# Second attention: probabilities times values as fp32 products on one fp32 copy of the turned probabilities

## The edit

The values are kept as one fp32 tensor, the turned probabilities are copied once as fp32, the even groups by ScalarE and the odd ones by VectorE, and each head is one fp32 product in place of three fp16 ones. The subtractions of VectorE (in both attentions), GpSimd's copies of the values and the filler products of TensorE ahead of three of the four groups are gone. TensorE's list of steps is written out for all 16 tiles in place of a loop.

```diff
-        v1h = sb("v1h", [P, T, NH, DH + 1], f16)
-        v1l = sb("v1l", [P, T, NH, DH + 1], f16)
+        v1 = sb("v1", [P, T, NH, DH + 1])
...
-        vch, vcl = take([2, NH, DH + 1], f16), take([2, NH, DH + 1], f16)
         pr1 = take([2, 4 * P])
-        pTh, pTl = take([2, 4 * P], f16), take([2, 4 * P], f16)
+        pT = take([2, 4 * P])
...
-            steps(pool, T, [(2, values), (0, add), (4, c_power), (3, later_keys)], peel=T)
+            steps(pool, T, [(0, add), (4, c_power), (3, later_keys)], peel=T)
...
             def attend(k):
                 pe.wait_ge(a_ptc, k.t + 1)
-                pe.wait_ge(a_vl, k.t + 1)
+                pe.wait_ge(a_vc, k.t + 1)
...
             def c_values(s):
                 def step(k):
-                    if s > 0:
-                        idle_products(1, bank(k.p)[:, NH * (DH + 1):BLK], gate_row[:, 0:BLK - NH * (DH + 1)])
-                    pe.wait_ge(c_tl, k.t * 4 + (s + 1))
+                    pe.wait_ge((c_tc, c_tl)[s % 2], k.t * 2 + s // 2 + 1)
                     if s == 0:
 
-                        pe.wait_ge(c_ql, min(T, k.t + 2) if isinstance(k.t, int) else k.t + 2)
-                        pe.wait_ge(c_vv, k.t + 1)
+                        pe.wait_ge(c_ql, min(T, k.t + 2))
                     for c in range(DC):
                         for par in range(2):
                             h = c * NBD + 2 * s + par
                             at = (2 * c + par) * P
-                            terms = ((pTh, vch), (pTh, vcl), (pTl, vch))
-                            for m, (a, v) in enumerate(terms):
-                                last = mm(bank(k.p)[:, h * (DH + 1):(h + 1) * (DH + 1)],
-                                          a[:, s % 2, at:at + P], v[:, k.p, h, :],
-                                          start=(m == 0), stop=(m == len(terms) - 1))
+                            last = mm(bank(k.p)[:, h * (DH + 1):(h + 1) * (DH + 1)],
+                                      pT[:, s % 2, at:at + P], v1[:, k.t, h, :], start=True, stop=True)
                     last.then_inc(c_v, 1)
...
-            steps(pe, T, stages)
+            steps(pe, T, stages, peel=T)
...
-                    act.copy(pTh[:, s % 2, :], bank(2 + s % 2)).then_inc(c_tc, 1)
+                    act.copy(pT[:, s % 2, :], bank(2 + s % 2)).then_inc(c_tc, 1)
...
-                stages.append(((s + 1) // 4, c_ptcopy((s + 1) % 4)))
+                if s % 2 == 1:
+                    stages.append(((s + 1) // 4, c_ptcopy((s + 1) % 4)))
...
-            steps(dve, T, [(4, a_norm), (0, a_finish), (2, a_v_low), (2, a_mask), (2, weights_low)])
+            steps(dve, T, [(4, a_norm), (0, a_finish), (2, a_mask), (2, weights_low)])
...
-            def c_low(s):
+            def c_turned(s):
                 def step(k):
-                    dve.wait_ge(c_tc, k.t * 4 + (s + 1))
-                    tt(pTl[:, s % 2, :], bank(2 + s % 2), pTh[:, s % 2, :], ALU.subtract).then_inc(c_tl, 1)
+                    dve.wait_ge(c_t, k.t * 4 + (s + 1))
+                    nc.vector.tensor_copy(pT[:, s % 2, :], bank(2 + s % 2)).then_inc(c_tl, 1)
...
-                stages.append((1, c_low(s)))
+                if s % 2 == 1:
+                    stages.append((1, c_turned(s)))
```

More of the change, by code:

```diff
@@ L288, in block_program @@
         ln_root = sem("ln_root")
-        a_xn, a_tr, a_trc, a_qk, a_qkc, a_v, a_vc, a_vl = [
-            sem(n) for n in ("a_xn", "a_tr", "a_trc", "a_qk", "a_qkc", "a_v", "a_vc", "a_vl")]
+        a_xn, a_tr, a_trc, a_qk, a_qkc, a_v, a_vc = [
+            sem(n) for n in ("a_xn", "a_tr", "a_trc", "a_qk", "a_qkc", "a_v", "a_vc")]
         folded, folded_c = sem("folded"), sem("folded_c")
@@ L312, in block_program @@
         st_done = sem("st_done")
-        c_xn, c_tr, c_trc, c_q, c_qc, c_ql, c_kh, c_kl, c_k, c_vv = [
-            sem(n) for n in ("c_xn", "c_tr", "c_trc", "c_q", "c_qc", "c_ql", "c_kh", "c_kl", "c_k", "c_vv")]
+        c_xn, c_tr, c_trc, c_q, c_qc, c_ql, c_kh, c_kl, c_k = [
+            sem(n) for n in ("c_xn", "c_tr", "c_trc", "c_q", "c_qc", "c_ql", "c_kh", "c_kl", "c_k")]
         c_s, c_sm, c_e, c_t, c_tc, c_tl, c_v, c_fin = [
@@ L419, in _ @@
             nc.gpsimd.memset(causal[:, :], 0.0).then_inc(pool_step, 1)
-            nc.gpsimd.memset(v1h[:, :, :, DH:DH + 1], 1.0)
-            nc.gpsimd.memset(v1l[:, :, :, DH:DH + 1], 0.0)
+            nc.gpsimd.memset(v1[:, :, :, DH:DH + 1], 1.0)
             nc.gpsimd.memset(ones[:, :], 1.0).then_inc(pool_step, 1)
@@ L523, in keys @@
                 ins.then_inc(c_k, 1)
[L526 to L532, removed]
             def add(k):
@@ L954, in v_copy @@
                 act.copy(v0[:, k.p, :], bank(4 + k.p)[:, 0:D])
-                act.copy(v1h[:, k.t, :, 0:DH],
+                act.copy(v1[:, k.t, :, 0:DH],
                          bank(4 + k.p)[:, D:2 * D].rearrange("p (h e) -> p h e", e=DH)).then_inc(a_vc, 1)
@@ L1214, in a_mask @@
                                         negate=True).then_inc(a_sm, 1)
[L1216 to L1219, removed]
             def a_finish(k):
```

## The computation

```python
kh = jnp.einsum('bshd,ed->bshe', kh, Wk)          # k = ctx, 16 heads of 16
qh = jnp.einsum('bshd,ed->bshe', qh, Wq)          # q = layernorm(x)
vh = jnp.einsum('bshd,ed->bshe', vh, Wv)          # v = ctx
scores = jnp.einsum('bqhd,bkhd->bhqk', qh, kh) / np.sqrt(16)
attn = jax.nn.softmax(scores, axis=-1)
out = jnp.einsum('bhqk,bkhd->bqhd', attn, vh)     # the products that change
...
x = x + _L0_xattn_ref(_layernorm(x), ctx, ctx, ...)
x = x + _L0_ffn_ref(_layernorm(x), ...)           # 8 experts, 2 per token
x = x + _L1_xattn_ref(ctx, _layernorm(x), ctx, ...)
x = x + _L1_ffn_ref(_layernorm(x), ...)           # quantised
```

## The kernel as it stood

| | before |
|---|---|
| time, median of 3 runs (lowest to highest) | 546.05 us (544.83 to 546.38) |
| time of the profiled execution | 544.7 us |
| its span | 543.0 us |
| TensorE (PE), busy share of the span | 81% |
| weight loads (PEld) | 65% |
| VectorE (DVE) | 82% |
| ScalarE (ACT) | 58% |
| GpSimd (POOL) | 46% |
| mean granted TensorE clock | 0.937 of full |

### One profiled run, no edit

How to read it: one execution, slowest core, us unless ns; L and a number is a source line. 1 busy time by engine, 2 the same in 40 slices (tenths; PEclk the granted TensorE clock), 3 DMA queues, 4 the chain that set the end, 5 groups by cost and what they waited for, 6 DMA issues and landing times.

```text
span 543.0 us, 14351 instructions
## 1 busy us (share of the span) xinstructions
PE 439.0 (81%) x5032; PEld 351.5 (65%) x5032; DVE 444.0 (82%) x1000; ACT 315.4 (58%) x775; POOL 247.5 (46%) x402
## 2 busy tenths in 40 slices
PE   3487877875799999999999856988888982877693
PEld 2477776452699999999998743767767761332341
DVE  2488888678699998998899634899999987999893
ACT  1477777555243554445445343899999996365650
POOL 6011110000468666766666368488888841000054
PEclk9999999785899999999999995899999997799987
DMA  7365553133122223212312169300000000000012
GB/s 237 118 210 201 206 197 135 50 107 54 41 52 68 63 69 106 65 61 64 116 59 58 50 148 150 63 21 20 20 19 13 17 2 1 1 0 0 1 63 94
DMA packets 27570, 40.99 MB, mean 75 GB/s; under 512 B 5552, under 2 KB 22224, under 8 KB 27536
## 3 DMA queue, kind: packets, MB, share of 16 engines
q1 hardware_dynamic: 19088, 24.99, 14.4%
q0 software_dynamic: 7680, 15.51, 11.2%
q10 hardware_dynamic: 768, 0.09, 0.1%
HBM read 31.26 MB, written 9.32 MB: 75 GB/s over the span
## 4 chain that ended last, share of the span: by engine, by line
PE 40%; DVE 22%; ACT 16%; issue 12%; DMA 5%; DVEq 2%; POOL 1%; SPq 1%; ACTq 1%; POOLq 0%
PE ps L731 18%; PE ps L742 7%; ACT region_w L1072 5%; ACT region_w L1081 3%; DVE nm L1446 2%; ACT region_w L975 2%; PE ps L609 2%; DMA xs<-in_x 2%; DVE region_w L1550 2%; PE ps L635 2%; DVE region_w L1572 2%; PE ps L640 1%; DVE region_w L1453 1%; PE ps L720 1%; ACT region_w L1065 1%
## 5 line engine op out<-in xcount | busy, mean ns | idle before, releaser
L731 PE MATMUL ps<-region_r,region_x 128*128 128x128 f16 x1872 | 112.2, 220 | 3.6 <-DVE region_x L1360 2.0
L731 PEld LDWEIGHTS ps<-region_r,region_x 128*128 128x128 f16 x1872 | 108.8, 99 | 5.5 <-issue 2.7
L1072 ACT ACTIVATE region_w<-ps,nm 128x128 f32<-128x128 f32 x256 | 77.3, 435 | 6.9 <-DVE nm L1446 6.9
L491 POOL DMA_INDIRECT planes<-region_r,dest_i x39 | 48.4, 1241 | 44.5 <-DVE region_r L1353 44.5
L1010 ACT ACTIVATE region_r<-ps 128x512 f32<-128x512 f32 x39 | 23.3, 597 | 75.6 <-PE ps L731 75.6
L742 PE MATMUL ps<-region_r 128*128 128x256 f16 x468 | 58.7, 276 | 2.2 <-DVE region_r L1347 2.2
L484 POOL DMA_INDIRECT xg_row<-rows_kept,source_i x39 | 39.7, 1017 | 32.3 <-DVE source_i L1319 16.3
L1453 DVE TENSOR_TENSOR region_w<-ps,region_w 128x512 f16<-128x512 f32 x64 | 43.9, 686 | 6.9 <-ACT region_w L1081 4.6
L742 PEld LDWEIGHTS ps<-region_r 128*128 128x128 f16 x468 | 44.7, 99 | 7.4 <-DVE region_r L1366 2.5
L1446 DVE TENSOR_REDUCE nm<-ps 128x4 f32<-128x512 f32 x64 | 43.5, 681 | 3.8 <-PE ps L813 3.8
L1081 ACT CAST region_w<-ps 128x512 f16<-128x512 f32 x64 | 42.6, 666 | 2.8 <-PE ps L823 2.7
(11 more groups left out here) (244 smaller groups left out, 1010.5 us busy)
## 6 DMA issues: line engine op xcount, KB each, us to landing
region_x<-in_experts SPq DMA_DIRECT2D x16, 768.0 KB, 4.4
xs<-in_x SPq DMA_DIRECT2D x4, 512.0 KB, 9.1
region_r<-in_ctxT POOLq DMA_DIRECT2D x16, 128.0 KB, 3.4
rows_kept<-region_x SPq DMA_DIRECT2D x16, 128.0 KB, 2.3
region_w<-in_ctxT SPq DMA_DIRECT2D x16, 128.0 KB, 2.1
out_x<-region_r SPq DMA_DIRECT2D x16, 128.0 KB, 1.7
xs<-planes POOLq DMA_DIRECT2D x2, 768.0 KB, 10.7
region_x<-planes SPq DMA_DIRECT2D x4, 256.0 KB, 4.1
```

The source lines that it names most:

```text
L491: pool.indirect_dma_start(out=planes[:, :], in_=y_out[:, n % 2, :], in_offset=None, out_offset=bass.IndirectOffsetOnAxis(ap=dest_i[:, n:n ...
L731: last = mm(bank(1 + 2 * k.p + n // HC)[:, n % HC * P:(n % HC + 1) * P], w[:, c, n * P:(n + 1) * P], xgT[:, k.p, (a + c) * P:(a + c + 1) * P],
L1072: last = act.activation(pr1[:, s % 2, j * P:(j + 1) * P], bank(4 + s)[:, j * P:(j + 1) * P], ACT.Exp, bias=nm1[:, s, j:j + 1])
```

## Timing with the edit

The kernel now needs 18.7% more time.

The changed kernel takes 648.29 us (646.51 to 648.93, four runs) against 546.21 us on the same chip: a ratio of 1.187 with a 95% interval of 1.184 to 1.190. It is slower by 102 us, all of it in the second attention: the stage starts within 1 us of the same time in both traces, and from its last value product to the end of the span it is 89.5 us before and 89.1 us after.

What follows compares the result with a forecast made beforehand. TensorE was to bound the second attention at 7.4 us a tile against 7.19: 16 x 0.2 = about 3 us lost, about 1 us back in the last tiles, so 548 us (0.36% slower), range 538 to 556 us.

Steps and rivals of the forecast that it cites:

- TensorE's 7.3 us a tile: Second attention: TensorE's need per tile after the change, 4.05 us remaining work plus 4 x 0.82 us of fp32 value products.
- TensorE would set the pace after: Second attention: with VectorE's subtractions gone, TensorE binds at 7.4 us a tile, against 7.19 us before.
- the four fp32 products of a group of four heads would hold TensorE for 0.82 us: Second attention's value products: eight instructions with 17 columns take about 0.82 us a group, against 0.43 us for twelve fp16 products.
- a tile for 7.4 us: Second attention: TensorE's 7.3 us a tile with some leftover waits becomes 7.4 us, against 7.19 us before.
- VectorE set the pace before, at 7.19 us a tile: Second attention before the change: VectorE's operations run almost without a gap and bound the tile at 7.19 us.
- ScalarE would not bind after: Second attention: ScalarE loses two copies and will not bind after the change.
- The 5.8 us that VectorE was to come down to: Second attention: VectorE falls by about 1.2 us a tile to 5.8 us, with two plain copies left.
- the removal in the first attention would give next to nothing: First attention: VectorE's subtraction lies ahead of a wait for ScalarE, so removing it gains next to nothing.
- The 1 us that the last tiles were to give back: End of second attention: the last tiles' waits for the subtraction vanish, about 1 us back.
- The rival with a faster result: Second attention: fp32 weight loads at 0.08 us or less, TensorE 6.6 us a tile, about 537 us; faster by over 0.3%: 0.35.

## Afterwards

### Why the prediction was wrong

The prediction was 548 us; the kernel takes 648.29 us. The main cause is TensorE's clock: it stands at 1.2 GHz through the whole second attention (0.50 from 341 to 551 us), where the kernel before ran that stage at 2.4 GHz (1.00 from 346 to 448 us). With one burst of 40 filler products (products whose results nobody uses) put into its first tile, which adds 5.8 us of work and brings the clock up, the changed kernel took 556.27 us.

- The step that failed: TensorE's 7.3 us a tile was put together from durations at the full clock (the rows that it used, at 105 and 379 us, ran at 1.00), as if the stage had that clock whatever ran in it; a change of the clock was put at nothing, without a reason. The rows of the kernel before showed the contrary at the entrance: 0.50 from 330 to 341 us, behind a wait of 7.14 us for the rows that come back from the experts of the layer ahead. With three fp16 products a head in the stage the clock then came up at about 345 us; with the fp32 ones in their place it did not. A tile took 14.11 us in place of the 7.51 us that it takes at the full clock, and (14.11 - 7.51) x 15 = 99 us; the longer tile at the full clock adds (7.51 - 7.19) x 15 = 4.8 us. Together that is 103.8 us, beside a difference of the spans of 646.4 - 543.0 = 103.4 us.
- That TensorE would set the pace after: right. It has no idle time in the stage, and VectorE is busy for 89.64 of 210 us.
- That the four fp32 products of a group of four heads would hold TensorE for 0.82 us, and a tile for 7.4 us: right at the full clock, where the runs with a burst of filler products measured 0.82 and 7.51 us. At the clock that the changed kernel got they are 1.57 and 14.11 us.
- That VectorE set the pace before, at 7.19 us a tile, and that ScalarE would not bind after: the 7.19 us are right, the rest is not shown. From 346 to 448 us VectorE was busy for 96.98 us and ScalarE for 95.32 us, and the chain of work that ended last, taken from 372 to 400 us, runs through ScalarE for 53% of that time and through VectorE for 21%. The 5.8 us that VectorE was to come down to is 7.19 - 1.2 = 6.0 by the prediction's own numbers. In the changed kernel with one fp16 product a head, where TensorE has waits, a tile took 5.9 us, and ScalarE was the busier of the two (57.70 us of 59.17, VectorE 56.42). None of this bears on the loss.
- That the removal in the first attention would give next to nothing: nothing speaks against it. The second attention's first projection starts at 329.8 us in place of 330.5, but in runs of the changed kernel that were edited only behind that point it starts anywhere from 326.9 to 330.2 us.
- The 1 us that the last tiles were to give back was not seen: from the last tile's projection to its last value products it is 15.6 us before and, with the burst in the first tile, 16.1 us, the last 2 of them at half the clock.
- The rival with a faster result, fp32 weight loads of 0.08 us or less an instruction: it falls. At the full clock an instruction takes 0.82 / 8 = 0.10 us.

What was ruled out as the cause: the missing fillers, single such products that the kernel before has ahead of three of a tile's four groups of value products (with them back the clock stays at 0.50, 656.45 us; the kernel before without them takes 547.18 us beside 547.85 us) and the written-out list of steps (the changed kernel with fp16 in place of fp32 for the two operands, so without the low halves, has the same list and takes 520.99 us, its clock up in the first tiles). That the form of the products keeps the clock from rising is shown by that last run, since only the type of two tensors differs. What in that form does it stays open; it was not tried apart. It is not that the fp16 products raise the clock: in that run they had held TensorE for only 0.6 us when it rose. In the run with the burst in the first tile the clock fell again at the end of the stage, from 1.00 to 0.50, where only fp32 value products and the turning of probabilities (transposes on TensorE) were left, and TensorE was idle there for only 0.24 us; which of the two lets it fall was not tried apart either.

The Trainium skill, page "TensorE: Matmul & The Clock Gate", section "What's actually happening", says that "the default state is throttled, and activity releases the throttle". The traces agree in part: in the kernel before the clock stood at 0.50 behind a wait and came up at about 345 us as the stage ran. But in the changed kernel an engine that the records call busy for 210 us on end stayed at 0.50, so busy time as the profile counts it was not enough here.

### What to carry to other kernels

Before a stage's TensorE time is added up from rows, see at which granted clock those rows ran, at which clock the stage is entered, and where in it the clock comes up: a change of the instructions around that point can leave the clock down for the whole stage. If TensorE is busy throughout at 0.50, a short dense burst at the entrance is a cheap test and may be the mend; here 5.8 us of it made the kernel 92 us faster. Replacing three fp16 products by one fp32 product was no gain for TensorE even at the full clock: with 17 columns the two fp32 instructions of a product cost 0.20 us and the three fp16 ones 0.11 us, and TensorE then set the pace, at 7.51 us a tile in place of 7.19.

### What the runs showed of the hardware

The clock depends on what came before as well as on the work at hand. The same instructions ran at 1.2 GHz to the end of the stage when they entered at 1.2 GHz (0.50 from 341 to 551 us), and at 2.4 GHz for over 100 us when a burst had brought the clock up ahead of them (1.00 from 351 to 458 us), in both cases with no idle time of TensorE. At the end of the stage, with only fp32 value products and turnings left, the clock fell to 0.50 (464 to 465 us) while TensorE was busy.

An fp32 product with 17 columns is two instructions, each with its own load of 128x128 weights, at 0.10 us each at the full clock and 0.196 us at half; an fp16 one takes 0.43 / 12 = 0.036 us. The same page of the Trainium skill, in "Weight-path perf modes — Fast Weight Load (FWL) and DoubleRow", says that the fast load of weights is on when "the number of weights is 128 and the input dtype is not FP32", so for these fp32 products it would be off. The rows agree in direction: the median load for the value products is 192 ns in the run with the burst in the first tile, most of it at the full clock, against 96 ns for fp16 in the kernel before. Whether the load is the whole of the difference between the products, no run here shows.
